# A small projection (dt_proj) as three row tiles of TensorE, in a four-layer Mamba tower on eight cores

## What was changed

dt_proj was three matmuls of 128 rows, of which 13 carry data, into one bank. Now each of its three output chunks has a row tile of 32 rows of its own: the weights of chunk c lie on partitions 32c to 32c+12, dtlow holds the low-rank rows three times, and each chunk is written to a bank of its own (the two of the former psC and that of psX2, now one tensor). The low-rank rows are copied three times, the weights of a layer come in three transfers, and one memset of dtlow falls away.

```diff
-        dtw_sb = sb("dtw_sb", [128, LAYERS, DI])
+        dtw_sb = sb("dtw_sb", [C * 32, LAYERS, 128])
-        dtlow = sb("dtlow", [128, PAD])
+        dtlow = sb("dtlow", [C * 32, PAD])
-        psC = pb("psC", [128, 2, 512])
-
-        psX2, psZ = pb("psX2", [128, 512]), pb("psZ", [128, 512])
+        psXin = pb("psXin", [128, C, 512])
+        psC, psX2 = psXin[:, 0:2, :], psXin[:, 2, :]
+
+        psZ = pb("psZ", [128, 512])
-        dt_in = psX2[:, 0:C * PAD].rearrange("p (c n) -> p c n", c=C)[:, :, 0:NTOK]
+        dt_in = psXin[:, :, 0:NTOK]
...
-                sp.dma_start(dtw_sb[0:RANK + 1, 0, :], dt_w[0]).then_inc(ld_xp, 16)
+                for c in range(C):
+                    sp.dma_start(dtw_sb[c * 32:c * 32 + RANK + 1, 0, :], dt_w[0][:, c * 128:(c + 1) * 128]).then_inc(ld_xp, 16)
                 sp.dma_start(outw_sb[:, 0, :, :], out_w[0]).then_inc(ld_lay[0], 16)
...
                 def dt_proj(l):
-                    pe.wait_ge(dtlow_done, l + 1)
                     for c in range(C):
-                        mm = pe.matmul(psX2[:, c * PAD:(c + 1) * PAD], dtw_sb[:, l, c * 128:(c + 1) * 128],
-                                       dtlow[:, :], start=(c == 0), stop=(c == C - 1), skip_group_check=True)
+                        rows = slice(c * 32, (c + 1) * 32)
+                        pe.wait_ge(dtlow_done, C * l + c + 1)
+                        mm = pe.matmul(psXin[:, c, 0:PAD], dtw_sb[rows, l, :], dtlow[rows, :], start=True, stop=True)
                     mm.then_inc(dt_mm, 1)
...
                 def x_proj_out(l):
                     dve.wait_ge(xp_mm, l + 1)
-                    dve.tensor_copy(dtlow[0:RANK, 0:NTOK], psB[0:RANK, 1, 0:NTOK]).then_inc(dtlow_done, 1)
+                    for c in range(C):
+                        dve.tensor_copy(dtlow[c * 32:c * 32 + RANK, 0:NTOK], psB[0:RANK, 1, 0:NTOK]).then_inc(dtlow_done, 1)
...
-                dve.memset(dtlow[:, :], 0.0).then_inc(low_set, 1)
-                dve.wait_ge(low_set, 1)
-                dve.memset(dtlow[0:32, :], 1.0).then_inc(pads_set, 1)
+                dve.memset(dtlow[:, :], 1.0).then_inc(pads_set, 1)
```

More of the change, by code:

```diff
@@ L264, in tower_program @@
         ld_exp = [sem(f"ld_exp{p}") for p in range(PAIRS)]
-        zeros_set, dtw_zero, low_set, pads_set, misc_set, mask_set, dA_zero = sem("zeros_set"), sem("dtw_zero"), sem("low_set"), sem("pads_set"), sem("misc_set"), sem("mask_set"), sem("dA_zero")
+        zeros_set, dtw_zero, pads_set, misc_set, mask_set, dA_zero = sem("zeros_set"), sem("dtw_zero"), sem("pads_set"), sem("misc_set"), sem("mask_set"), sem("dA_zero")
         sel_done, acap_done, ea_done, na_done = sem("sel_done"), sem("acap_done"), sem("ea_done"), sem("na_done")
@@ L298, in tower_program @@
         MISC = 6
-        LDLAY, LDFFN, LDEXP = 16 * 3, 16 * 6, 16 * 10
+        LDLAY, LDFFN, LDEXP = 16 * 5, 16 * 6, 16 * 10
         up_bank = ((psC[:, 0, :], psC[:, 1, :]), (psB[:, 0, :], psB[:, 1, :]))
@@ L330, in _ @@
                         sp.dma_start(xpw_sb[:, l, :, :], xp_w[l]).then_inc(ld_lay[l], 16)
-                        sp.dma_start(dtw_sb[0:RANK + 1, l, :], dt_w[l]).then_inc(ld_lay[l], 16)
+                        for c in range(C):
+                            sp.dma_start(dtw_sb[c * 32:c * 32 + RANK + 1, l, :],
+                                         dt_w[l][:, c * 128:(c + 1) * 128]).then_inc(ld_lay[l], 16)
                         sp.dma_start(outw_sb[:, l, :, :], out_w[l]).then_inc(ld_lay[l], 16)
@@ L542, in _ @@
                     if l == 0:
-                        pe.wait_ge(ld_xp, 32)
+                        pe.wait_ge(ld_xp, 64)
                     else:
```

## The computation

```python
xz = x @ inw.T;  xin, z = split(xz)                  # 192 -> 2 x 384
xc = silu(causal_conv4(xin) + convb)
dt, Bs, Cs = split(xc @ xpw.T, [12, 28])             # rank 12, 16 states
dt = softplus(dt @ dtw.T + dtb)                      # 12 -> 384
dA = exp(dt * A);  dBu = (dt * xc) * Bs
h_t = dA_t * h_(t-1) + dBu_t;  y_t = sum_n h_t * C_t # 16 states, 16 steps
y = (y + xc * Dp) * silu(z);  out = y @ outw.T
```

## Where the time went without the edit

| | before |
|---|---|
| time of the profiled execution | 122.36 us |
| its span (slowest core; the cores have 119.3 to 120.3) | 120.3 us |
| PE busy | 107.3 us (89%) |
| DVE busy | 80.5 us (67%) |
| ACT busy | 69.7 us (58%) |
| POOL busy | 50.6 us (42%) |
| granted TensorE clock | 9 tenths or more in all slices but the last |
| chain that ended last, by engine | PE 49%, issue 14%, POOL 12%, DVE 8%, ACT 7%, DMA 5% |

### One profiled run, no edit

One profiled execution on the slowest core, in us unless ns is written; L12 is line 12 of the kernel. 1 busy time (PEld: TensorE's weight loads), 2 busy tenths in 40 slices (PEclk: granted clock), 3 DMA queues, 4 the chain that ended last, 5 costly groups with the idle time before them and its releaser, 6 DMA issues.

```text
span 120.3 us, 2603 instructions; the slowest of 8 cores (119.3 to 120.3 us)
## 1 busy us (share of the span) xinstructions
PE 107.3 (89%) x908; PEld 80.0 (66%) x908; DVE 80.5 (67%) x220; ACT 69.7 (58%) x188; POOL 50.6 (42%) x67
## 2 busy tenths in 40 slices
PE   6989978988997898997989889798989999999960
PEld 2349857875886787596788669688854424747830
DVE  5727879973749997483999627699915589634121
ACT  0454789924679990658997076899413345428010
POOL 5002299874139981415998061799600000000000
PEclk9999999999999999999999999999999999999995
DMA  3899999100029999999999999999700000000000
GB/s 97 204 219 186 246 253 222 32 0 3 5 57 275 228 207 204 264 255 264 222 259 269 219 241 212 222 231 225 194 8 0 5 0 0 0 5 0 0 0 16
DMA packets 8068, 16.70 MB, mean 139 GB/s; under 512 B 1948, under 2 KB 4440, under 8 KB 8056
## 3 DMA queue, kind: packets, MB, share of 16 engines
q1 hardware_dynamic: 7112, 16.19, 58.0%
q10 hardware_dynamic: 944, 0.35, 1.4%
HBM read 16.49 MB, written 0.05 MB: 137 GB/s over the span
## 4 chain that ended last, share of the span: by engine, by line
PE 49%; issue 14%; POOL 12%; DVE 8%; ACT 7%; DMA 5%; ACTq 2%; POOLq 0%
PE psY L480 19%; PE psY L615 7%; DMA selc<-in_sel_dram 5%; DVE acc L819 5%; POOL dtA L1097 4%; PE psO L489 4%; POOL hs L1106 3%; PE psY L526 3%; POOL Bd L1089 3%; PE psB L595 2%; PE psC L595 2%; PE psC L375 2%; POOL xd L1133 2%; ACT dA L697 2%; PE psX L606 2%
## 5 line engine op out<-in xcount | busy, mean ns | idle before, releaser
L480 PE MATMUL psY<-hs,ident 128*128 128x192 f32 x128 | 23.2, 334 | 1.7 <-POOL hs L1106 1.6
L480 PEld LDWEIGHTS psY<-hs,ident 128*128 128x128 f32 x128 | 20.4, 189 | 4.0 <-POOL hs L1106 3.6
L1106 POOL TENSOR_TENSOR hs<-hs,Cb 128x384 f32<-128x384 f32 x20 | 19.5, 998 | 1.4 <-DVE hs L867 1.4
L691 ACT ACTIVATE dA<-dt,na_sb 128x60 f32<-128x60 f32 x72 | 17.7, 329 | 0.0
L1097 POOL TENSOR_TENSOR dtA<-dt,na_sb 128x384 f32<-128x384 f32 x20 | 16.7, 862 | 0.2
L526 PE MATMUL psY<-zeros 128*128 128x512 bf16 x35 | 10.8, 450 | 1.0 <-DVE zeros L927 1.0
L711 ACT ACTIVATE squares<-psO 64x192 f32<-64x192 f32 x4 | 1.3, 324 | 16.1 <-PE psO L489 16.1
L697 ACT ACTIVATE dA<-dtA 128x360 f32<-128x360 f32 x20 | 10.0, 502 | 0.4
L615 PE MATMUL psY<-wo_sb,hs 128*64 128x192 f32 x96 | 8.5, 329 | 0.0
L773 ACT ACTIVATE dA<-hb 128x384 f32<-128x384 f32 x8 | 4.1, 522 | 6.4 <-DVE hb L1008 6.2
L867 DVE TENSOR_TENSOR_SCAN hs<-dA,psX 128x384 f32<-128x384 f32 x8 | 7.5, 940 | 0.0
(11 more groups left out here) (173 smaller groups left out, 233.9 us busy)
## 6 DMA issues: line engine op xcount, KB each, us to landing
wo_sb<-in_wo_dram SPq DMA_DIRECT2D x8, 576.0 KB, 17.5
wia_sb<-in_wi_dram SPq DMA_DIRECT2D x8, 288.0 KB, 15.4
inw_sb<-in_in_w_dram SPq DMA_DIRECT2D x3, 576.0 KB, 5.9
bi_sb<-in_bi_dram SPq DMA_DIRECT2D x2, 768.0 KB
wib_sb<-in_wi_dram SPq DMA_DIRECT2D x16, 96.0 KB, 15.8
outw_sb<-in_out_w_dram SPq DMA_DIRECT2D x4, 288.0 KB, 5.1
xpw_sb<-in_xp_w_dram SPq DMA_DIRECT2D x4, 192.0 KB
wia_sb<-in_wi_dram SPq DMA_DIRECT2D x8, 96.0 KB, 15.4
```

Source lines behind the costliest of these rows:

```text
L480: mm = pe.matmul(y_in, ident[:, :], by_state(unit(hs, i), i)[:, :, n, :], start=False, stop=last, skip_group_check=True)
L691: a = act.activation(seqs(by_state(unit(dA, i), i)[:, c, n, :])[:, :, 1:T], seqs(dt[:, c, :])[:, :, 1:T], ACT.Exp, scale=na_sb[:, l, c, U0 ...
L1106: pool.tensor_tensor(by_state(unit(hs, i), i), by_state(unit(hs, i), i), Cb[:, U0[i]:U0[i] + n, :].unsqueeze(1).to_broadcast([128, C, n, N ...
```

## A guess before measuring

It took each layer's end to be set by GpSimd feeding TensorE, started by BT. 122.36 + 1.3 (copies, four layers) + 0.4 (outw_sb in layer 0) = 124.1 us; forecast 124.0 us, range 123.0 to 125.1.

## Measured

Change in run time: +4.3%.

The kernel after takes 127.98 us (median of 4 runs, 126.78 to 128.52) against 122.46 us before (122.26 to 122.99). The ratio is 1.0426, with a 95% interval from 1.0339 to 1.0513: slower by 5.5 us between the medians and by 5.2 us by the ratio, which compares the means of the executions in the chip's faster state alone.

A forecast was written before the change was run, and what follows sets the result against it.

The forecast's parts named there:

- TensorE's clock should stay where it is: TensorE over the whole kernel: granted clock unchanged by the earlier dt, with no term in the sum.
- Two more copies cost 0.28 to 0.4 us: VectorE's queue in x_proj_out: two extra copies delay BT, Bd and the first dtA about 0.33 us, 1.3 us in four layers.
- What moves BT moves the layer: Each layer's end: GpSimd builds Bd once BT is written and feeds TensorE, so BT about 0.33 us later delays the layer.
- The row tiles end at most 0.15 us earlier, and little of it reaches the end: dt_proj's six passes (0.94 us): tiles overlap but the third waits for its copy; dt comes earlier, Bd does not.
- The later issue of outw_sb costs 0.4 us: Layer 0: two more weight loads delay outw_sb's issue 1.0 us; VectorE's wait in wsum before x_proj_out grows, counted as 0.4 us.

## Afterwards

### Why the prediction was wrong

It forecast the right side (slower) for a third of the loss: 124.0 us, in a range of 123.0 to 125.1, against 127.98 measured. The main cause of the outcome is one that it had ruled out. The 32-row matmuls of dt_proj, together with VectorE's longer hold, let TensorE's granted clock fall to half in one to three layers of every core. With three matmuls of zeros in TensorE's wait for u (VectorE's product of dt and xc), and nothing else changed, the clock stayed whole inside the layers and the kernel after took 124.45 us (ratio to the kernel before 1.0167, where it had been 1.0426): 3.2 to 3.5 us of the 5.5 were the clock.

**"TensorE's clock should stay where it is."** This is the step that failed: the change of clock stood in the sum as nothing, and no row was given for that. The mean granted clock fell from 0.990 or more on every core to between 0.959 and 0.984, with 14 stretches at half clock inside the layers, where there had been none. A layer with one of 3.4 us lasts 0.9 to 1.3 us longer. What brings them on: with two extra copies but dt_proj on 128 rows there were 4 such stretches and 124.99 us; with dt_proj on rows 0 to 31 instead, the same six passes in 0.93 us for 0.94, the same waits within 0.01 us and the same bank, there were 14 and 127.64 us. Row tiles with a single copy, without the longer hold of VectorE, had 9 and took 123.61 us; there the passes are shorter (0.50 us) and the wait for u longer (0.86 us, 0.70 before). So beside the added copies the row count is the larger part of the lost clock, and the waits add to it. What 32 rows do without any longer wait was not run. The Trainium skill (TensorE: Matmul & The Clock Gate, What's actually happening) has the clock follow from how busy TensorE has been; the dips behind a longer wait for u agree, but here stages of equal matmul time (0.94 and 0.93 us) ended differently, so time alone, as a profile shows it, did not tell them apart. Why fewer rows lower the clock is not shown by any run.

**"Two more copies cost 0.28 to 0.4 us."** Mis-sized: they cost 0.59 us. The prediction took the 0.14 us between the copy and the next operation as the price of another copy. That holds for a copy that writes to the same partitions: two extra copies to partitions 0 to 11 put bits 0.26 us later. The change writes to partitions 32 and 64, and each such copy started only after the one before had ended (0.21 us each, 0.24 us apart), as did bits behind the last. The Trainium skill (VectorE: DVE Perf Modes, Two Vector instructions with no wait between them) says it so: an instruction whose output starts in another group of 32 partitions than the last output into the same memory starts only when the earlier ones have finished. The trace agrees.

**"What moves BT moves the layer."** The prediction had the layer follow BT, VectorE's copy of B, through Bd, the GpSimd product built from it. That path did not set the layer. With two extra copies into the same partitions Bd came 0.26 us later and the layer 0.08 us, and the time stayed (122.74 us), so that path has slack, about 0.3 us by the run that moved Bd by 1.3 us. What carried the delay was u: Bd, 0.6 us late, came to lie beside it, and u then took 0.84 us instead of 0.36 in all four layers. With Bd held until u was done, u took 0.36 us again. That makes the end of u 0.45 us later and the layer 0.43 us longer, and over five kernels the layer moved with the end of u one to one within 0.03 us, also where Bd had not moved. It comes to 1.7 us in four layers; that the forecast had 1.3 us here is luck, as it came by another way. The Trainium skill (SBUF — State Buffer, Who interferes with whom) states that a VectorE instruction with two inputs in SBUF contends with a GpSimd instruction that reads SBUF; u and Bd are such a pair, and the trace agrees.

**"The row tiles end at most 0.15 us earlier, and little of it reaches the end."** The first half held: the passes took 0.90 us instead of 0.94, since they wait for the copies one by one. The second did not: with one copy they took 0.50 us, u ended 0.17 us earlier, and a layer at full clock was 0.18 us shorter, so what the tiles give to u reaches the end of the layer whole. The lower clock took it back (ratio 1.0057 to the kernel before).

**"The later issue of outw_sb costs 0.4 us."** It cost nothing. VectorE's wait for outw_sb that the prediction read (0.43 us) stood on one core of eight before the change, and it stands on none after; the first copy of layer 0 starts between 13.1 and 13.9 us after (13.0 to 14.1 before). The sum was 0.4 us too high here, which hid as much of what it lacked.

The sum as it came: 122.5, and 1.7 to 2.0 for VectorE and u (by the layers and by the ratio with the matmuls of zeros), and 3.2 to 3.5 for the clock.

### What to carry to other kernels

Making matmuls smaller can cost more than it saves where TensorE has waits around them (here 0.7 to 0.9 us in each layer): look at the granted clock by core first, and price a change of row count with a run of that alone. Before a small copy is put into a tight stretch of VectorE, look at which partitions it writes to, and at which GpSimd instruction the next product of two SBUF tiles will then run beside. A delay is priced by the path that sets the layer's end, less that path's slack, and not one to one: Bd 0.26 us later cost 0.08 us here, and the end of u 0.45 us later cost 0.43 us.

### What the runs showed of the hardware

Two extra 12x64 copies from PSUM cost 0.26 us and no kernel time (ratio 0.9991) when they write to the same partitions as the first, and 0.59 us when they write to partitions 32 and 64; the kernel is then 2.0% slower, by 0.43 us in each layer and by a half-clock stretch on four of the eight cores.

Three 32-row tiles of TensorE ran side by side in 0.50 us where three 128-row matmuls took 0.94 us; three 32-row matmuls in one row group took 0.93 us, no less than with 128 rows.

With durations and waits equal within 0.01 us, 32 rows instead of 128 in 12 matmuls of a kernel of some 470 lowered the granted clock of die 0 from a median of 0.999 to 0.959 and of die 1 from 0.984 to 0.975, and cost 2.1% of the time (1.0413 less 1.0201). In the kernel with the three tiles and three copies, three 128x512 bf16 matmuls of zeros in each layer took such dips inside the layers away completely.

VectorE's product of two SBUF tiles of 128x192 fp32 took 0.36 us alone and 0.84 us where a GpSimd product of 128x384 fp32 had started 0.2 us before it.
